# Cross attention with two heads side by side, x normed two tiles ahead, and another order at the seam to the experts

### Which function is being tuned?

```python
# x: (8, 512, 256), ctx: (8, 64, 256); 16 heads; the keys and values have one head that all share
q = (layernorm(x) @ W_q).reshape(8, 512, 16, 64).transpose(0, 2, 1, 3)
k, v = ctx @ W_k, ctx @ W_v                              # (8, 64, 64) each
scores = einsum("bhqd,bkd->bhqk", q, k) / sqrt(64)
scores = where(tril(ones(512, 64)), scores, -1e9)
out = einsum("bhqk,bkd->bhqd", softmax(scores), v)       # (8, 16, 512, 64)
x = x + merge_heads(out) @ W_o
y = layernorm(x)
logits = y.mean(1) @ gate_w.T + gate_b                   # 4 experts, the top 2 of them per batch
x = x + einsum("be,ebsd->bsd", softmax(logits) * top2_mask, all_experts(y))   # encoder layers, width 1024
```

### What does the change do?

The 64-row operands WqT, Wo, kT and vT now fill 128 partitions: the even head in rows 0 to 63, the odd head in rows 64 to 127, and Wk and Wv come doubled from the host. G is formed for two heads at a time, in a bank of 1024 columns, and its evictions alternate between ScalarE and VectorE. The loads at the start are reordered and waited for in three groups. In a step, both halves of the scores stand ahead of the transpose of the probabilities. That transpose, its eviction and the product behind it go in halves. The first part of x's layer norm is taken two tiles ahead and placed behind the shift of the scores, where ScalarE computes the exponential. SyncE stores x1, then the split weights of the step before, then x2. At the seam the loads of the second pair's weights precede two fills of the stacks, the last tile's product with VW is split around one of the first pair's maxima, and in the first pair one shift DMA precedes the exchange of the inverse sums.

```diff
-        WqT = sb("WqT", [DK, H, D])
-        Wo = sb("Wo", [DK, H, D])
+        WqT = sb("WqT", [P, H // 2, D])
+        Wo = sb("Wo", [P, H // 2, D])
+        sb("to_the_end_of_the_stacks", [P, 2, H // 2, D])
         ctxT = sb("ctxT", [P, C, B * SC])
-        kT = sb("kT", [DK, B * SC])
-        Wk = sb("Wk", [P, C, DK])
-        Wv = sb("Wv", [P, C, DK])
-        vT = sb("vT", [DK, B, SC])
-        vT_b = sb("vT_b", [DK, SC])
+        kT = sb("kT", [P, B * SC])
+        Wk = sb("Wk", [P, C, 2 * DK])
+        Wv = sb("Wv", [P, C, 2 * DK])
...
-            for t in range(2):
+
+            def load_x(t):
                 sp.dma_start(xt[:, t, :], dram["x"][0, t * P:(t + 1) * P, :]).then_inc(x_in[t], DMA)
+
             for dst, src in ((ctxT, dram["ctxT"].rearrange("(c p) n -> p c n", p=P)),
                              (Wk, dram["Wk"].rearrange("(c p) n -> p c n", p=P)),
-                             (Wv, dram["Wv"].rearrange("(c p) n -> p c n", p=P)),
-                             (WqT, dram["WqT"]), (ident, dram["ident"]), (Wo, dram["Wo"])):
-                sp.dma_start(dst[:], src).then_inc(consts_in, DMA)
-            for t in range(2, T):
-                sp.dma_start(xt[:, t, :], dram["x"][0, t * P:(t + 1) * P, :]).then_inc(x_in[t], DMA)
-
-            def store_tile(bm, t, n, prefetch):
+                             (Wv, dram["Wv"].rearrange("(c p) n -> p c n", p=P))):
+                sp.dma_start(dst[:], src).then_inc(kv_in, DMA)
+            sp.dma_start(WqT[:], dram["WqT"]).then_inc(wq_in, DMA)
+            load_x(0)
+            sp.dma_start(ident[:], dram["ident"]).then_inc(rest_in, DMA)
+            load_x(1)
+            sp.dma_start(Wo[:], dram["Wo"]).then_inc(rest_in, DMA)
+            load_x(2)
+            load_x(3)
+
+            def store_x1(bm, t, n, prefetch):
                 rows = slice(t * P, (t + 1) * P)
-                sp.wait_ge(x2_ready, n + 1)
+                sp.wait_ge(x1_ready, n + 1)
                 if prefetch:
                     sp.dma_start(xt[:, t, :], dram["x"][bass.ds(bm + 1, 1), rows, :].rearrange(
                         "o p d -> p (o d)")).then_inc(x_in[t], DMA)
                 sp.dma_start(out[bass.ds(bm, 1), rows, :].rearrange("o p d -> p (o d)"),
                              x1[:, t, :]).then_inc(tile_stored[t], DMA)
+
+            def store_x2(bm, t, n):
+                rows = slice(t * P, (t + 1) * P)
+                sp.wait_ge(x2_ready, n + 1)
...
+            def pieces_of(b, t, last):
+                for r in A_PIECES[t]:
+                    store_piece(b, r)
+                    if not (last and r >= 4):
+                        load_piece(b, r + 2)
 
             def steps(b, first, last):
                 for t in range(T):
...
                             gates.early()
                         if t == 3:
                             experts.early()
+                    bm = b if t >= 2 else b - 1
                     if behind(first, t, 2):
-                        store_tile(b if t >= 2 else b - 1, (t - 2) % T, b * T + t - 2, not (last and t >= 2))
+                        store_x1(bm, (t - 2) % T, b * T + t - 2, not (last and t >= 2))
                     if last and t == T - 1:
                         experts.first_fills()
+                    if behind(first, t, 1):
+                        pieces_of(b if t else b - 1, (t - 1) % T, last and t > 0)
+                    if behind(first, t, 2):
+                        store_x2(bm, (t - 2) % T, b * T + t - 2)
...
-            pe.wait_ge(consts_in, 6 * DMA)
+            pe.wait_ge(kv_in, 3 * DMA)
             for n, w in enumerate((Wk, Wv)):
                 for c in range(C):
-                    last = pe.matmul(bank[n][0:DK, :], w[:, c, :], ctxT[:, c, :], start=(c == 0), stop=(c == C - 1))
+                    last = pe.matmul(bank[n][:], w[:, c, :], ctxT[:, c, :], start=(c == 0), stop=(c == C - 1))
                 last.then_inc(kv_mm, 1)
+            pe.wait_ge(kv_sb, 1)
+            pe.wait_ge(wq_in, DMA)
+
+            for n in range(C * H // 2):
+                c, j = divmod(n, H // 2)
+                if n >= 2:
+                    pe.wait_ge(g_sb[n % 2], n // 2)
+                for k in range(2):
+                    half = slice(DK * k, DK * k + DK)
+                    last = pe.matmul(score_banks[n % 2][:, 512 * k:512 * k + 512], WqT[half, j, c * P:(c + 1) * P],
+                                     kT[half, :], start=True, stop=True)
+                last.then_inc(g_mm, 1)
+            pe.wait_ge(rest_in, 2 * DMA)
             pe.wait_ge(kv_sb, 2)
-
-            for n in range(C * H):
-                c, h = divmod(n, H)
-                if n >= 2:
-                    pe.wait_ge(g_sb, n - 1)
-                pe.matmul(bank[n % 2][:], WqT[:, h, c * P:(c + 1) * P], kT[:], start=True,
-                          stop=True).then_inc(g_mm, 1)
-            pe.wait_ge(g_sb, C * H)
...
-                for m in range(M):
-                    last = pe.transpose(attnT_bank[:, m, :], attn[:, t % 2, m * P:(m + 1) * P], ident[:])
-                last.then_inc(attnT_mm, 1)
-
-            def attend(n):
-                pe.wait_ge(attnT_sb, n + 1)
+                for half in range(2):
+                    for m in range(4 * half, 4 * half + 4):
+                        last = pe.transpose(attnT_bank[:, m, :], attn[:, t % 2, m * P:(m + 1) * P], ident[:])
+                    last.then_inc(attnT_mm, 1)
+
+            def attend(n, halves=(0, 1)):
                 if due(n):
                     pe.wait_ge(x1_ready, n)
-                for m in range(M):
-                    last = pe.matmul(out_bank[:, 0:D], attnT[:, m, :], VW[:, m, :], start=(m == 0), stop=(m == M - 1))
-                last.then_inc(out_mm, 1)
+                for half in halves:
+                    pe.wait_ge(attnT_sb, n * 2 + (half + 1))
+                    for m in range(4 * half, 4 * half + 4):
+                        last = pe.matmul(out_bank[:, 0:D], attnT[:, m, :], VW[:, m, :], start=(m == 0), stop=(m == M - 1))
+                    if half == 1:
+                        last.then_inc(out_mm, 1)
...
                     scores(b, t, n, 0)
+                    scores(b, t, n, 1)
                     if behind(first, t, 1):
                         turn_attn((t - 1) % T, n - 1)
-                    scores(b, t, n, 1)
                     if not (last and t == T - 1):
                         turn_xn((t + 1) % T, n + 1)
...
-            for n in range(0, C * H):
-                c, h = divmod(n, H)
+            act.copy(vT[:].rearrange("p b s -> p (b s)"), bank[1][:]).then_inc(kv_sb, 1)
+            for n in range(0, C * H // 2, 2):
+                c, j = divmod(n, H // 2)
                 act.wait_ge(g_mm, n + 1)
-                act.copy(G[:, c, h, :, :].rearrange("p b s -> p (b s)"), bank[n % 2][:]).then_inc(g_sb, 1)
+                act.copy(G[:, c, 2 * j:2 * j + 2, :, :].rearrange("p h b s -> p (h b s)"),
+                         score_banks[0][:]).then_inc(g_sb[0], 1)
...
-                act.wait_ge(attnT_mm, n + 1)
-                act.copy(attnT[:].rearrange("p m n -> p (m n)"),
-                         attnT_bank[:].rearrange("p m n -> p (m n)")).then_inc(attnT_sb, 1)
+                for half in range(2):
+                    act.wait_ge(attnT_mm, n * 2 + (half + 1))
+                    act.copy(attnT[:, 4 * half:4 * half + 4, :].rearrange("p m n -> p (m n)"),
+                             attnT_bank[:, 4 * half:4 * half + 4, :].rearrange("p m n -> p (m n)")).then_inc(attnT_sb, 1)
...
-                    if not (last and t == T - 1):
-                        inverse_root(0, n + 1)
                     if behind(first, t, 2):
                         inverse_root(1, n - 2)
                     if t == 2 and not first:
                         x2T_low_part(b - 1)
                     if last:
                         experts.beside(t)
+                    if not (last and t >= 2):
+                        inverse_root(0, n + 2)
...
-                    ahead = not (last and t == T - 1)
-                    if ahead:
-                        norm_x_begin((t + 1) % T, b if t + 1 < T else b + 1)
                     if behind(first, t, 2):
                         finish_begin((t - 2) % T, n - 2, b if t >= 2 else b - 1)
-                    if ahead:
+                    if not (last and t == T - 1):
                         norm_x_end((t + 1) % T, n + 1)
                     a, src = largest(t, n)
                     shift(a, src)
                     if behind(first, t, 2):
                         finish_end((t - 2) % T, n - 2)
+                    if not (last and t >= 2):
+                        norm_x_begin((t + 2) % T, b if t + 2 < T else b + 1)
                     sums(t, n)
...
             norm_x_begin(0, 0)
             norm_x_end(0, 0)
+            norm_x_begin(1, 0)
+            for n in range(1, C * H // 2, 2):
+                c, j = divmod(n, H // 2)
+                dve.wait_ge(g_mm, n + 1)
```

(87 more changed lines are left out.)

### What does the profiler show before the change?

One profiled execution on the slowest core, in us unless ns is written; L12 is line 12 of the kernel. 1 busy time (PEld: TensorE's weight loads), 2 busy tenths in 40 slices (PEclk: granted clock), 3 DMA queues, 4 the chain that ended last, 5 costly groups with the idle time before them and its releaser, 6 DMA issues.

```text
span 1887.9 us, 29135 instructions
## 1 busy us (share of the span) xinstructions
PE 1693.7 (90%) x10064; PEld 1007.1 (53%) x10064; DVE 1310.7 (69%) x2262; ACT 996.2 (53%) x1540; POOL 635.3 (34%) x596
## 2 busy tenths in 40 slices
PE   6888888878799998999999999999999999999877
PEld 2455555554246465555556464646555564646346
DVE  0577777766567877767776868777777768687734
ACT  3343344323456565556656565665656665656552
POOL 0245444451023324233333233332333332323234
PEclk9999999987789999999999999999999999999897
DMA  3244444665555766566575656575656757554531
GB/s 82 76 165 167 178 164 164 208 154 143 116 139 137 179 143 166 122 163 149 135 171 142 159 138 158 137 192 130 159 139 146 168 143 165 138 139 90 169 103 40
DMA packets 152743, 272.59 MB, mean 144 GB/s; under 512 B 24868, under 2 KB 63908, under 8 KB 150436
## 3 DMA queue, kind: packets, MB, share of 16 engines
q1 hardware_dynamic: 152612, 270.90, 55.5%
HBM read 164.41 MB, written 46.66 MB: 112 GB/s over the span
## 4 chain that ended last, share of the span: by engine, by line
PE 45%; DVE 16%; DMA 13%; issue 12%; ACT 6%; POOL 5%; SPq 2%; POOLq 0%; ACTq 0%; DVEq 0%
PE b_shared L1217 10%; DMA z_turned<-o_raw 8%; PE b_shared L1201 7%; PE b_st L1148 7%; PE b_o L1163 6%; DVE neg_max L1516 5%; PE b_max L1126 5%; DMA stack<-shift 3%; ACT prob_b L1350 2%; POOL w_parts L440 2%; PE b_shared L1176 2%; PE a_bank L229 2%; DMA z_scratch<-rz_turned 1%; PE b_shared L1100 1%; DVE r L1523 1%
## 5 line engine op out<-in xcount | busy, mean ns | idle before, releaser
L1516 DVE TENSOR_REDUCE neg_max<-b_max 128x2 f32<-128x1024 f32 x507 | 620.5, 1224 | 294.7 <-PE b_max L1126 290.2
L1350 ACT ACTIVATE prob_b<-b_st 128x1024 f32<-128x1024 f32 x512 | 526.2, 1028 | 474.4 <-PE b_st L1148 473.0
L1148 PE MATMUL b_st<-stack 49*128 49x512 f32 x1024 | 262.2, 508 | 23.7 <-DMA stack<-shift 13.9
L1163 PE MATMUL b_o<-prob_b,v_aug 128*32 128x512 f32 x2048 | 280.4, 620 | 0.1
L1400 POOL TENSOR_TENSOR rstd_b<-var_eps_b,minus_half 128x1 f32<-128x1 f32 x128 | 91.2, 713 | 559.2 <-DVE var_eps_b L1522 559.2
L1126 PE MATMUL b_max<-stack 48*128 48x512 f32 x1014 | 232.7, 454 | 43.2 <-DVE neg_max L1516 37.7
L1148 PEld LDWEIGHTS b_st<-stack 49*128 49x128 f32 x1024 | 98.7, 188 | 240.7 <-ACT prob_b L1350 111.0
L1393 POOL TENSOR_TENSOR hid_parts<-hid_full,hid_parts 128x512 fp32r<-128x512 f32 x128 | 168.9, 1320 | 153.3 <-ACT hid_full L1334 153.3
L1217 PE MATMUL b_shared<-w,hid_parts 128*128 128x256 f32 x1536 | 202.3, 286 | 5.8 <-DVE act_parts L1547 4.9
L1217 PEld LDWEIGHTS b_shared<-w,hid_parts 128*128 128x128 f32 x1536 | 188.7, 191 | 23.3 <-issue 22.0
L1126 PEld LDWEIGHTS b_max<-stack 48*128 48x128 f32 x1014 | 99.1, 191 | 102.4 <-DVE neg_max L1516 81.7
(11 more groups left out here) (125 smaller groups left out, 2100.8 us busy)
## 6 DMA issues: line engine op xcount, KB each, us to landing
stack<-qk_parts SPq DMA_DIRECT2D x384, 128.0 KB, 5.6
w_a<-w_scratch SPq DMA_DIRECT2D x32, 1024.0 KB, 5.7
w<-w_scratch SPq DMA_DIRECT2D x64, 512.0 KB, 5.3
w_scratch<-w_parts SPq DMA_DIRECT2D x48, 512.0 KB, 3.8
w_b<-w_scratch SPq DMA_DIRECT2D x16, 1024.0 KB, 7.1
w_full<-in_w_all SPq DMA_DIRECT2D x48, 256.0 KB, 3.9
rows<-in_rows SPq DMA_DIRECT2D x16, 768.0 KB, 5.2
x2T_scratch<-x2T_parts_a SPq DMA_DIRECT2D x8, 1024.0 KB, 3.9
```

The lines of the kernel that those rows point to most:

```text
L1148: last = pe.matmul(st_banks[:, k, :], k_stack[stack_rows(h, 1), h // 2, kc * P:(kc + 1) * P], q_stack[stack_rows(h, 1), h // 2, :], start= ...
L1163: last = pe.matmul(o_bank[32 * j:32 * j + 32, :], v_aug[:, odd, kc, first:first + VW], prob[:, (s - 1 + j // 2) % RING, j % 2, :], start=( ...
L1350: act.activation(prob[:, s % RING, :, :].rearrange("p n q -> p (n q)"), st_banks[:].rearrange("p n q -> p (n q)"), ACT.Exp).then_inc(prob_ ...
L1516: dve.tensor_reduce(neg_max[:, g, qc, half:HG:2], max_banks_of(n, m)[:], X, ALU.max, negate=True).then_inc(max_done, 1)
```

### How fast was the old version?

| what | before |
|---|---|
| median time | 1888.11 us |
| the profiled execution, its own time | 1889.59 us |
| its span in the trace | 1887.9 us |
| busy over the span: TensorE, VectorE, ScalarE, GpSimd | 90%, 69%, 53%, 34% |
| 0 to 20 us: TensorE busy, share of the DMA engines | 2.69 us, 0.82 |
| key and value products (line 221), from 17.31 us | 5.50 us |
| 245 to 295 us, inside the batches: busy TensorE, VectorE, granted clock | 44.01 us, 38.57 us, 1.00 |
| 430 to 445 us, the seam: busy TensorE, granted clock | 9.88 us, 0.61 |
| 490 to 504 us, the first pair: busy TensorE, granted clock | 4.94 us, 0.70 |
| 504 to 526 us: busy TensorE, granted clock | 19.23 us, 0.50 |

### Faster or slower?

Change in run time: -3.3%.

The changed kernel took 1825.62 us, the median of four runs (1822.70 to 1827.56), against 1888.11 us for the kernel before; the ratio is 0.9674, 95% interval 0.9652 to 0.9695. The profiled execution has a span of 1825.8 us, 62.1 us shorter than before.

What follows compares the result with a forecast made beforehand. The prediction took TensorE's in-order list to bound stage A: the last constant, then G's products, then its own work plus waits in the batches. 1888 - 20 (start) - 34 (batches) - 5 (seam) = 1829 us, range 1812 to 1848.

Steps and rivals of the forecast that it cites:

- TensorE's 47.5 us of idle time: Batches: TensorE's waits before the transposes of the probabilities, the transposes of xn and the scores: 26.9, 13.4 and 7.2 us.
- 26.9 for GpSimd's share of the probabilities: Batches: putting both score halves first gives GpSimd 1.7 us more per tile, above the mean wait of 0.84.
- 13.4 for xn: Batches: TensorE's 13.4 us wait before the transposes of xn, removed by norming two tiles ahead.
- counted 34 of them: Batches of the cross attention: 34 us taken as the gain out of TensorE's 47.5 us of idle time.
- the two lists: Batches: VectorE needs about 8.7 us a tile by instruction durations, TensorE 9.5, so TensorE stays the limit.
- a danger: Strongest way to end slower: fuller VectorE list and ScalarE's halved copies become the limit, reordered DMAs delay the seam; about 1905 us.
- The start: Start: key products begin after three loads at some 6 us, G at about 12.5; first scores some 20 us earlier.
- The forecast had 20: G's duration: sixteen overlapping pairs take some 15 us, but copies of 1.0 to 1.2 us empty each bank, so 20.
- The seam: Seam to the experts: the stacks' fill no longer stands behind the store of x2; 5 us with the moved shift DMA.
- the shift DMA: Seam: the shift DMA that moves, counted within the seam's 5 us without a size of its own.
- The experts: Experts' stage, over 1300 us: stays as it is, no gain counted.

### Why was the prediction right, and where it was not?

The forecast was 1829 us, in a range of 1812 to 1848, as the sum 1888 - 20 - 34 - 5. The kernel took 1825.6 us, and by the traces the gain is 22.1 us up to the first scores, 34.8 in the batches of the cross attention and 4.7 at the seam to the experts, and 0.6 in the experts.

**The main cause.** More than half of the gain lies in the batches of the cross attention: from the first scores to the end of the last, 346.3 us became 311.5. TensorE's idle time there fell from 43.8 to 12.8 us, and its busy time, for the same work, by 3.7. The idle time could fall because two limits of nearly equal length were lifted at once. One was the ring from the scores through VectorE, ScalarE and GpSimd back to the transposes of the probabilities: with the transposes put back between the two halves of the scores, and all else as changed, the stretch took 339.2 us and the kernel 1845.6. The other was VectorE's own list with its waits for the exponential and for GpSimd's inverse root, 60.9 us before the change and 3.1 after it: with the norm of x put back to one tile ahead, the stretch took 340.7 us and the kernel 1851.2. With both put back it took 348.2 us, and the kernel 1865.6. A third part, the copy of the transposed probabilities in halves, has to stand beside the two; without it the stretch took 333.4 us.

**The batches: the size right, the step to it wrong.** The prediction took TensorE's 47.5 us of idle time as separate terms (26.9 for GpSimd's share of the probabilities, removed by the order of TensorE; 13.4 for xn, removed by the norm) and counted 34 of them. The total held, but the terms don't stand by themselves. Against the kernel with both put back, the order alone gains 7.5 us and the norm alone 9.0, not 26.9 and 13.4; together they gain 36.7. Once TensorE no longer waits for GpSimd, it waits for xn, 33.4 us in all; once xn is early, it waits for GpSimd, 36.0 us. The prediction also compared the two lists as they would be with both changes, 8.7 us a tile for VectorE and 9.5 for TensorE, and this comparison held. Measured, VectorE is busy 8.5 us a tile, TensorE 9.3, and the step takes 9.7. The 34 itself was chosen within the 47.5 and not worked out from either list, so that it lies within 1 us of the 34.8 measured is in part luck.

**A part not priced.** The prediction gave the copy of the transposed probabilities in halves no term of its own and named it only as a danger. The new order needs it: with the scores no longer behind the transposes, a whole copy of 1.0 us lies open. With the whole copy put back the stretch took 333.4 us and the kernel 1845.6, with 28.3 us of idle time before the product with VW, so only 12.9 of the 34.8 us were left.

**The start: 20 us forecast, 22.1 measured.** The key products start at 5.83 us, as forecast (6), and G at 11.4 us instead of 12.5. From its first product to the first scores G takes 20.5 us instead of 30.6. The forecast had 20, because each bank must be emptied by a copy; measured, the copy of a bank, 1.24 us on VectorE, and the 1.15 us of products behind it alternate. That the two heads overlap in the array was read from the experts' products; with both heads in the same rows the products alone took 27.7 us without a gap, G took 29.1 us, and the first scores came 9.4 us later. The Trainium skill, page "TensorE: Matmul & The Clock Gate", Part 3 on packing small matmuls, says that products whose operands lie in distinct row groups run concurrently; the trace agrees, with 1.15 us for a pair in other rows against 27.73 / 16 = 1.73 us in the same. Not foreseen was that the loads themselves landed sooner: with all constants waited for again, TensorE started at 12.9 us and not at 17.3. So of the 11.5 us by which it starts earlier, 7.0 are the waits for fewer loads and 4.5 the faster landing.

**The seam: 5 us forecast, 4.7 measured.** The first fill of the stacks is issued 1.6 us after the last scores, and was issued 5.0 us after them. TensorE's wait for it is 2.26 us instead of 4.85, and the first maxima start 10.2 us after the last scores instead of 13.6. With the store of x2 again ahead of the fill, and the other two orders put back with it, the fill is issued 4.5 us after the last scores, and 3.0 us returned. The granted clock from the last scores to the first exponential is 0.74, and was 0.70. The prediction's term named the shift DMA too, but it stands behind the first exponential and so outside the 4.7 us; the two exponentials around it in the first pair lie 4.3 us apart instead of 5.1, a gain of 0.8 us. The order of the second pair's weights was not run by itself.

**The experts: unchanged, as forecast,** at 1446.0 and 1445.4 us. Their time also varies most where nothing in them was changed. In the profiled execution of the kernel with the transposes put back it was 1434.9 us, at a granted clock of 0.971 over its span against 0.963. The median of that kernel lies 20.0 us above the changed one and its stretch 27.7 us above. The stretches are therefore the better measure of each part, though each comes from one execution.

### What carries over to other kernels?

Where engines hand a tile round in a ring, the waits of the busiest engine are not a list of savings. Work out the time of one step for every ring and for every engine's in-order list with its waits: a change is worth at most the distance to the next longest of them. Here two changes that gain 7.5 and 9.0 us alone gained 36.7 together. So try them together before either is thrown away.
An instruction of a helper engine that is waited for in the same step, and that stands behind bulk work of that engine, holds up the engine that waits for it. Here its input was made a step earlier, in a gap where the producer waited anyway; to place the instruction ahead of the bulk work is another way, and was not tried. When a reordering takes away work that hid a copy, cut the copy in pieces that the consumer can start on.

### What did the runs show of the hardware that was not expected?

VectorE's last part of the norm of x got slower by being early. In the kernel before, all of it from 60 to 340 us took the same time. The view of the tile xt over 60 to 340 us, with the instruction's shortest, median and longest duration in ns, of the kernel before:

```profile
L487 DVE TENSOR_SCALAR xn<-xt,mv_x,rstd_x x25: 411/412/416, 70.1 to 333.1; 128x256 f32<-128x256 f32 x25
```

The same of the kernel after, with the same shapes:

```profile
L524 DVE TENSOR_SCALAR xn<-xt,mv_x,rstd_x x28: 413/921/1481, 63.8 to 331.7; 128x256 f32<-128x256 f32 x28
```

The timeline of VectorE and GpSimd in the kernel after shows what runs beside a long and a short one:

```profile
236.17 1.48 DVE L524 TENSOR_SCALAR xn<-xt,mv_x,rstd_x 128x256 f32<-128x256 f32 x1
236.24 2.54 POOL L476 TENSOR_TENSOR w_parts<-w_full,w_parts 128x512 fp32r<-128x512 f32 x2 [0.53 <-ACT w_parts L405]
...
255.74 0.41 DVE L524 TENSOR_SCALAR xn<-xt,mv_x,rstd_x 128x256 f32<-128x256 f32 x1
255.87 0.69 POOL L467 TENSOR_TENSOR rstd<-var_eps,minus_half 128x1 f32<-128x1 f32 x1 [0.59 <-DVE var_eps L520]
```

GpSimd's two weight splits take 1.27 us each. At 236.17 us VectorE's instruction lasts until 237.65, some 0.14 us after the first of the two has ended; at 255.74 us, with only a 128x1 instruction beside it, it takes 0.41 us. With the norm put back to one tile ahead, VectorE waited for GpSimd's inverse root, which stood behind the splits, and its instruction took 412 ns again, 13.2 us for all 32. The Trainium skill, page "SBUF — State Buffer", section "Who interferes with whom", says that a VectorE instruction in a two-port mode, which tensor_scalar can enter, and a GpSimd instruction block each other in full and do not share. The durations agree with a wait until GpSimd's instruction ends; no view shows the mode of VectorE's instruction. By the records VectorE's started 0.07 us ahead of GpSimd's and still was the one that waited, so the start records do not tell which of the two holds the other up. It cost VectorE 29.6 - 13.2 = 16.4 us over the 32 tiles. How much of that reached TensorE was not tried; it still waits 5.3 us for xn, and all its idle time in the batches is 12.8 us.

The loads showed another thing. The same megabyte of Wo took 12.5 us to land in 64 partitions before the change. In 128 partitions, in the kernel that again waits for all constants at the start, it took 8.2 us. WqT, of the same size, went from 64 to 128 partitions with it, and the order of the small loads around the two differs. Which of these made the difference is open.
